# Later waits for the scatters that feed routed expert tiles in a macaron block

**Profiler page.** The page is one execution under the profiler, slowest core; times in us unless marked ns, Lnnn a source line. Parts: engine busy times, 40 slices in busy tenths (PEclk is TensorE's granted clock), DMA queues, the critical chain, the costliest instruction groups (busy, mean ns, idle before and its releaser), DMA issues.

```text
span 565.2 us, 20953 instructions
## 1 busy us (share of the span) xinstructions
PE 477.9 (85%) x7918; PEld 387.0 (68%) x7918; DVE 442.9 (78%) x1005; ACT 381.5 (67%) x707; POOL 310.6 (55%) x360
## 2 busy tenths in 40 slices
PE   0579799976996798888888997779889999989994
PEld 0468689765985366666666665556558799979983
DVE  6789797644888868989898988858449686779997
ACT  4788487754775166676767775656777676768884
POOL 7777477733575244575756241536533740677772
PEclk9999899999999579999999999989999999999998
DMA  9996777547877003130313735221125755873332
GB/s 267 326 337 197 217 130 172 140 122 160 165 157 189 14 21 100 37 112 25 107 34 100 208 112 161 75 74 42 40 63 114 176 138 129 160 160 104 84 84 61
DMA packets 125951, 72.28 MB, mean 128 GB/s; under 512 B 51872, under 2 KB 118688, under 8 KB 125856
## 3 DMA queue, kind: packets, MB, share of 16 engines
q1 hardware_dynamic: 118944, 56.78, 38.2%
q0 software_dynamic: 6912, 14.17, 9.8%
HBM read 18.88 MB, written 34.87 MB: 95 GB/s over the span
## 4 chain that ended last, share of the span: by engine, by line
PE 37%; DVE 29%; issue 12%; DMA 7%; ACT 6%; POOL 6%; SPq 2%; DVEq 0%; POOLq 0%; ACTq 0%
DVE negmax L1461 10%; PE bank L1685 5%; PE bank L1686 5%; PE bank L1687 5%; DVE pt L1320 5%; PE bank L1941 4%; DVE X L1337 3%; DMA pt<-sorted_x 3%; PE bank L1830 3%; PE bank L1822 3%; PE bank L1824 3%; POOL yg L738 2%; PE bank L2003 2%; ACT pt L1074 2%; PE bank L1971 2%
## 5 line engine op out<-in xcount | busy, mean ns | idle before, releaser
L738 POOL DMA_INDIRECT yg<-sorted_y,row x108 | 111.7, 1034 | 109.7 <-PE bank L1980 40.3
L1074 ACT ACTIVATE pt<-bank 128x768 f32<-128x768 f32 x128 | 103.7, 810 | 74.6 <-PE bank L1980 71.4
L1461 DVE TENSOR_REDUCE negmax<-bank 128x6 f32<-128x768 f32 x128 | 121.9, 955 | 29.7 <-PE bank L1958 27.8
L724 POOL DMA_INDIRECT sorted_x<-xs,row x108 | 114.4, 1059 | 53.1 <-issue 21.7
L1328 DVE SCALAR_TENSOR_TENSOR pt<-bank,pt 128x512 f32<-128x512 f32 x122 | 84.1, 690 | 54.8 <-PE bank L1687 42.8
L939 ACT ACTIVATE pt<-bank 128x512 f32<-128x512 f32 x122 | 72.8, 597 | 31.1 <-PE bank L1687 29.1
L1320 DVE TENSOR_TENSOR pt<-pt 128x512 f16<-128x512 f32 x122 | 83.2, 682 | 0.2
L945 ACT ACTIVATE pt<-pt 128x512 f16<-128x512 f32 x122 | 76.2, 625 | 2.3 <-DVE pt L1328 2.1
L1941 PE MATMUL bank<-zc 63*64 63x128 f16 (+1 forms) x1024 | 48.3, 266 | 30.8 <-DVE negmax L1461 25.9
L1822 PE MATMUL bank<-w2h,pt 128*128 (+1 forms) x488 | 69.7, 219 | 2.4 <-ACT pt L945 1.4
L1824 PE MATMUL bank<-w2l,pt 128*128 (+1 forms) x488 | 69.2, 220 | 0.0
(11 more groups left out here) (184 smaller groups left out, 1296.2 us busy)
## 6 DMA issues: line engine op xcount, KB each, us to landing
sorted_y<-yb SPq DMA_DIRECT2D x82, 128.0 KB
sorted_x<-zeros SPq DMA_DIRECT2D x2, 2944.0 KB, 14.1
zc<-qk_rows SPq DMA_DIRECT2D x72, 64.0 KB
qk_rows<-qksplit SPq DMA_DIRECT2D x16, 256.0 KB
sorted_x<-zeros SPq DMA_DIRECT2D x1, 2432.0 KB, 12.7
sorted_x<-zeros SPq DMA_DIRECT2D x1, 2176.0 KB, 10.9
X<-x_in SPq DMA_DIRECT2D x8, 256.0 KB, 5.1
zc<-w_up SPq DMA_DIRECT2D x8, 256.0 KB, 5.6
```

Of the source, the lines that this page charges most:

```text
L724: ps.indirect_dma_start(out=sorted_x[s], out_offset=bass.IndirectOffsetOnAxis(ap=row[:, s, k, t:t + 1], axis=0), in_=xs[:, R0[s] + t, :], ...
L738: ps.indirect_dma_start(out=yg[:, a % D_YG, k, :], out_offset=None, in_=sorted_y[s], in_offset=bass.IndirectOffsetOnAxis(ap=row[:, s, k, t ...
L1074: s_.activation(pt[:, hg, (u % 2) * 768:(u % 2 + 1) * 768].rearrange("p (a n) -> p a n", a=2), bank[:, B_ST:B_ST + 2, 0:384], ACT.Exp, sca ...
L1461: v_.tensor_reduce(negmax[:, q % 2, k], bank[:, b0:b0 + 2, 0:384].rearrange("p a (s k) -> p a s k", k=P), AX.X, ALU.max, negate=True).then ...
```

**Starting point.**

| | before |
|---|---|
| median of 3 runs | 572.36 us |
| lowest and highest of them | 566.91 and 1555.83 us |
| profiled execution, its own time | 566.98 us |
| its span in the profile | 565.2 us |
| granted TensorE clock, mean | 0.973 |
| PE busy | 477.9 us (85%) |
| DVE busy | 442.9 us (78%) |
| ACT busy | 381.5 us (67%) |
| POOL (GpSimd) busy | 310.6 us (55%) |
| the 108 scatters, POOL busy | 114.4 us, 1059 ns each |

**Reference program.**

```python
x = x + 0.5 * ffn(layernorm(x), gate_w, w1, w2, w3)
x = x + attn(layernorm(x), WQ, WK, WV, WO)      # 16 heads of 8, causal
x = x + 0.5 * ffn(layernorm(x), gate_w, w1, w2, w3)

def ffn(flat, ...):                              # 8 experts, hidden 256, top 2
    weights, idx = top_k(softmax(flat @ gate_w.T), 2)
    combine = one_hot(idx) * (weights / weights.sum())
    h1 = einsum('nd,ehd->neh', flat, w1); h3 = einsum('nd,ehd->neh', flat, w3)
    y = einsum('neh,edh->ned', silu(h1) * h3, w2)
    return einsum('ned,ne->nd', y, combine)
```

**Modification.** The number of scatters that go without a wait falls from 12 to 6. The others of set 0 wait for down products done, one unit for every 10/7 scatters, counted from the seventh. Those of set 1 wait for down products from unit 12 on, 0.52 units a scatter. Those of set 3 wait for down products from the first unit of set 2 on, 0.7 units a scatter; before they waited for hidden values three units on, 0.6 units a scatter.

```diff
-            FREE = 12
+            FREE = 6
...
             def first_pace(n):
 
-                if n >= FREE:
-                    pool.wait_ge(hi_done, done((n - FREE) * 7 // 10, D_H))
+                own = 2 * RT[0]
+                if FREE <= n < own:
+                    pool.wait_ge(y_ready, done((n - FREE) * 7 // 10, D_HID))
+                elif n >= own:
+                    pool.wait_ge(y_ready, done((own - FREE) * 7 // 10 + (n - own) * 52 // 100, D_HID))
...
             for d in range(2 * RT[3]):
-                pool.wait_ge(hi_done, done(U_TILE[2] + LAG + 6 * d // 10, D_H))
+                pool.wait_ge(y_ready, done(U_TILE[2] + 7 * d // 10, D_HID))
                 scatter(3, d // 2, ks=[d % 2])
```

**After the run.** Slower: a run takes 0.93% more time than it did.

| | before | after |
|---|---|---|
| median of 30 runs | 569.02 us | 574.45 us |
| ratio, 95% interval | | 1.0093 [1.0071, 1.0115] |
| profiled execution, its own time | 566.98 us | 575.55 us |
| its span in the profile | 565.2 us | 573.8 us |
| granted TensorE clock, mean | 0.973 | 0.961 |

The kernel became 0.93% slower, 5.4 us by the medians. The two profiles stand 8.6 us apart, because that of before is a little faster than its median and that of after a little slower; so a shift read from the two traces is about 3 us larger than the typical one.

A forecast was written before the change was run, and what follows sets the result against it. Two limits take turns: TensorE's units of about 2.0 us, and GpSimd's scatters at the turn between routed sets. Terms summed to +1.9 us; forecast 571.5 us, range 565 to 581, from 566.98 profiled and a 572.36 median.

The forecast's parts named there:

- where it acts: Turn from first to second routed set: GpSimd's last scatter, landed at 117.54, and its load at 120.15 set the end.
- the stall at the first set: Scatter 23 goes at about 73.2, tile in at 78.0, TensorE wants it at 75.9: a new stall of some 2 us.
- the stall would be absorbed: TensorE's idle time of about 3 us ahead of the second set's first tile should take up the first set's stall.
- the second set's last scatter, 1.9 us later: Second set: scatter 24 waits for unit 12, so the last scatter, and the restart, come 1.9 us later.
- the layer norm's wait of 1.65: Second set: GpSimd's 1.65 us wait for the layer norm's statistics vanishes in scatter 24's delay of 3.5 us.
- the 3.5: Second set: scatter 24, started at 70.42 before, now waits for unit 12, at 73.9, so 3.5 us later.
- the two terms put at 0: Fourth set: its scatters start late, their units mostly done: 0. Fewer scatters beside the dense block may free DMA time: 0.
- The sum: All terms together, over the whole kernel: +1.9 us.
- The route that was named to the slower side: First set's loads, starting 9 us later, arrive more slowly than TensorE uses them; stalls over 10 us: 584 us.

**Why the prediction was wrong.**

**The main cause.** A unit is TensorE's work on 256 token slots with one expert, units 0 to 15 are those that need no scattered tokens, and scatters are counted from 0 through the first two sets. The last scatter of the first set, number 23, now waits for the down product of unit 11 and goes at 74.45 us in place of 64.20. All loads of that set wait for it, so TensorE stands still for 2.90 us ahead of the set's first tile and works at the 1.2 GHz level for the unit behind: 4.4 us. This stall then holds GpSimd's own row of scatters, so in the two profiles the second set's last scatter goes 5.9 us later, and the loads behind it, on which TensorE waits already, too. About 1.0 of the 5.9 us was there ahead of the stall and does not come from the first set's waits: with these alone changed, unit 11 was as early as before (71.90 against 71.92). The times bear it out. With the waits of the first set changed alone, the kernel took 575.3 us against 568.54, ratio 1.0113 [1.0052, 1.0174]; with the whole change but the first set's last scatter three units earlier the stall was gone and it took 571.41, 1.0047 [1.0012, 1.0081], in place of 1.0093 [1.0071, 1.0115] for the whole change. That is about half of the loss. The other half stays when the stall is gone, because the second set's scatters start later by themselves (1.8 us with their waits changed alone); while the stall is there, they add nothing to it.

**Right: where it acts.** The prediction said that the turn between the first two sets is bound by the last scatter and its load. The chain after runs the same way: the scatter starts at 121.17, takes 2.23 to land and 2.61 more for the load, and TensorE starts at 126.15; before, these two stood at 115.31 and 120.27.

**Right in kind, too small: the stall at the first set.** It was put at about 2 us: scatter 23 at 73.2, tile in at 78.0, wanted at 75.9. Measured was 2.90 of waiting and 1.2 or so for the half clock; between two down products 4.36 us were lost. Three small terms make up the 0.8 us by which the wait was longer: scatter 22, released by the down product, starts 0.24 us behind that product's eviction and not with it (73.19 against 72.95), the first load took 2.90 in place of 2.59, and TensorE started 0.19 behind it (79.78 against 79.59). That all units were 1.0 us later in this profile adds nothing, for it moves the tile and the time at which it is wanted alike. The clock was left out altogether.

**Wrong, the step that failed: that the stall would be absorbed in TensorE's idle time ahead of the second set.** That idle time is no slack: it is the wait for the second set's last scatter, and that scatter moves with the stall. In the changed kernel scatter 28 waits 2.96 us for the down product of unit 14, which comes 5.4 us later than before (83.25 against 77.86), 4.4 of them by the stall. With the old waits in the second set, and only the first set's changed, the stall reached GpSimd through the layer norm's statistics, for which it waited 5.08 us in place of 1.65, and the last scatter went at 121.77. So TensorE's wait at the second set did not shrink to take up the delay; it grew from 3.0 to 3.9 us, and behind it the granted clock was 0.60 over 4 us where it had been 1.00.

**Mis-sized: the second set's last scatter, 1.9 us later.** With the second set's waits changed alone it was 2.2 us later and the kernel 1.8 us slower (570.37 against 568.54), so for that part the sum held, in part by luck. Scatter 24 went 4.7 us later (75.09 against 70.42) where 3.5 were predicted, and 2.4 us of that were made up behind it, where only the layer norm's wait of 1.65 had been counted. For the whole change the 3.5 contradict the prediction's own numbers: with scatter 23 at 73.2 and 1.26 us from one scatter to the next, scatter 24 cannot go before 74.5. It went at 75.72, right behind 23. In the whole change the last scatter was 5.9 us later. The second set's own waits add nothing to the stall: with them the last scatter went at 121.17, with the old ones at 121.77. By the times the parts do not add up either (6.8 and 1.8 us alone, 5.4 together), though the first of these is known only to within 3.0 to 9.9 us.

**Not contradicted: the two terms put at 0.** The fourth set's waits alone measured 1.0030 [0.9987, 1.0072], its scatters waited 0.6 us in all for down products, and the loss of the whole change stands in full at 186 us, ahead of the second layer. Fewer scatters beside the dense units freed nothing that shows: with the first set's waits changed alone, the eviction of unit 11 stood at 71.90, before at 71.92.

**The number.** The sum was +1.9 us, against a measured rise of 5.4. The predicted 571.5 us was also not the sum on the median it was given beside: 572.36, a median of three runs, plus 1.9 makes 574.3, and 571.5 lies below that median. Over 30 runs the kernel before has 569.02. The time after, 574.45, lies within the range of 565 to 581 and within 2%, and that is partly luck, since the median it was built on was 3.3 us too high; the forecast of the change did not hold. The route that was named to the slower side, loads of the first set arriving more slowly than they are used up, did not occur: behind the stall the down products follow at 1.98 us again.

**What to carry to other kernels.**

Idle time of the bounding engine is slack only if what it waits for does not itself depend on that engine. Before a new stall is set off against a later wait, follow what that wait's releaser waits for: here GpSimd, whose in-order program holds waits for TensorE's units and VectorE's statistics. And where a consumer waits for the whole set, the pace of the set is judged by its last member: put that one early enough for landing and the first load (here 1.26 us from one scatter to the next, 2.2 us to land and 2.6 to 2.9 for the load) ahead of the unit that wants it.

**What the runs showed of the hardware.**

- Idle stretches of TensorE of similar length did not leave the same clock. Behind 2.90 us of idle at 79.78 it was granted 0.50 of full speed, behind 3.9 us at 126.15 0.60 over the next 4 us, but behind 3.0 us at 120.27 in the kernel before 1.00. Length alone does not decide it: at the same place, with the fourth set's waits changed alone, so with the same program up to there as before, 3.04 us were followed by 0.60. With the first set's waits changed alone 3.30 us were followed by 1.00, as these rows show (the first matmul behind the wait; then the stretch, with the busy time and instructions of TensorE, its weight loads, VectorE, ScalarE and GpSimd, the granted clock, the DMA share and GB/s). So a stall of about 3 us cost between nothing and 1.2 us or more in the matmuls behind it, and the same program got both from one profiled execution to another.

```profile
126.78 0.28 PE L1688 MATMUL bank<-pt,w1h 128*128 128x256 f16 x1 [3.30 <-DMA pt<-sorted_x]
...
126.00:130.00 4.00, 3.22 (x36) 2.92 (x36) 1.29 (x2) 1.85 (x4) 0.00 (x0) 1.00 0.53 133
```

- An indirect scatter landed 2.2 us after its start (2.22, 2.23), of which GpSimd itself was busy for 0.96; in one profile it was 4.04, and why is open. The Trainium skill, "DMA: Bandwidth & Descriptors", section "Anatomy of one DMA — SWDGE (gpsimd) path", gives about 2.0 us fixed for such a DMA and puts it mostly down to the confirmation that the last byte has landed. The length agrees; what it is made of no run here shows.
